# A graph layer and a gated expert mixture on one core: the prologue's TensorE bursts, parameters, last statistics and clearing put elsewhere

## The chip, the cores and the metric

The kernel runs on one core of one Trainium2 chip. The metric is the device time of that core in microseconds. The kernel before took 1459.45 us, the median of three runs (1459.07 to 1463.86).

## What is computed

`x` has 6250 rows (nodes) of 256, and there are 100000 edges `src`, `dst`, sorted by `dst`. First a graph layer on the normalised rows, then a mixture of eight three-layer experts, both added to `x`:

```python
def graph(Xe, src, dst, W_dis):                 # Xe = layernorm(x)
    q = Xe @ W_dis.T * 0.25                     # 16 columns a node
    E = sum(q[src] * q[dst], axis=-1)
    aij, rij = relu(E), relu(-E)
    A_sum, R_sum = segment_sum(aij, dst), segment_sum(rij, dst)
    XeA_sum = segment_sum(Xe[src] * aij[:, None], dst)
    return (XeA_sum + Xe * R_sum[:, None]) / (A_sum + R_sum + 0.01)[:, None]

def ffn(x, ...):                                # x = layernorm(x + graph)
    w = softmax(mean(x, axis=0) @ Wr + br)      # one batch: the mean is x itself
    h = relu(bn(x @ W1[e] + b1, g1, be1, m1, v1))
    h = relu(bn(h @ W2[e] + b2, g2, be2, m2, v2))
    return sum over e of w[e] * (h @ Wo[e] + bo)
```

## The kernel before, in words

The work has two stages with a barrier of all engines between them (the end of the first `nc.Block`; the instructions of the barrier carry line L134).

The **prologue** (L244 to L722) normalises the 49 blocks of 128 rows, multiplies them by q's weights, stores rows and q in a table in DRAM (`xn_table`), and works out from the sorted edges which 256 edges and which block each of 440 steps handles. The blocks come in nine chunks `CHUNK` = 4, 4, 8, 8, 8, 8, 4, 4, 1, numbered 0 to 8, and TensorE and ScalarE go through them in 25 pairs of blocks, `PAIRS`, u = 0 to 24: chunk 0 has pairs 0 and 1, chunk 1 pairs 2 and 3, chunk 2 pairs 4 to 7, chunk 3 pairs 8 to 11, chunk 4 pairs 12 to 15, chunk 5 pairs 16 to 19, chunk 6 pairs 20 and 21, chunk 7 pairs 22 and 23, chunk 8 pair 24. `XC` is 5, `TC` is 4 (selections), `SEL` is 18, `HW` is 15. Every engine's order is written out by hand, with semaphores between them:

- **SyncE** issues the loads of x by chunk (L253), of the edges, of the ten parameter vectors (L280) and of 15 expert weights (`load_raw`, L268, into the front of `acc`), then the stores of the low parts of these weights (`store_low`, L259), and after VectorE's `evac` the stores of the steps (L294) and of the turned rows (L299, L300) and the first two broadcasts of them into `hot_t` (L303).
- **GpSimd** makes constants, splits the 15 weights (L338, L340), waits for all table stores (L343) and for the first part of q (`q_split`), and then issues the first batch of eight gathers (L131) from the table.
- **ScalarE** normalises a pair (L397), takes roots of the variances (`deviations`, L369, placed by the table `AT`), copies turned pairs out of PSUM (`turned`, L375), scales the scores into the rows (`scores`, L381) and stores chunks of the table (L385). At the end it clears part of `acc` (L419).
- **TensorE** starts with dense matmuls on ones (`active`, L429) whose result nobody reads, turns q's weights (L434), and then for each pair: a matmul on ones of 256 columns (L470; for the first pair of chunks 2, 3 and 4 two of 512, L468), the transposes of the pair (`turn`, L477), and the scores of the pair before it (`score`, L490). Among them stand the prefix sums of the edges (L446, L447, at u = 9) and the turning of the parameters (L441, at u = 11). After pair 17 it waits for `bn_var`, because the parameters lie in a bank that the selections use, and then each of the pairs 18 to 21 is followed by one `selection` (L453). `rows_turned` (L460) comes last.
- **VectorE** takes the statistics of a chunk (`statistics`, L537 to L543) and their inverse (`inverse`, L548, L549), works out the steps (L563 to L588), builds the four selections (L598, L600), copies the parameters out of PSUM (L607, L609, `bn_var`), splits q in three bf16 parts (`split_q`, L615 to L619, first for chunks 0 to 4, later for the rest), waits for the fourth selection (`sel_used`), and then runs the chain L634 to L660 that ends with `evac`. Behind it come the biases and batch-norm factors (L667 to L676), the copies of the turned rows (L680), the second `split_q`, and two clearings of `acc` (L685, L688). `acc` is 12642 columns wide: the first 7680 (`X_AT`) hold the raw weights until their low parts are stored, the next part holds x of chunks 5 to 8 until the table has it.

The **main stage** then runs 110 batches of four steps over the engines, with the experts of 16 groups of rows beside them, in slots; its lines (L801 and up) are not touched.

## Time and profile before

| | |
|---|---|
| median of the timed runs | 1459.45 us (1459.07 to 1463.86) |
| the profiled execution | 1466.18 us, of which the span from first to last instruction is 1464.1 us |
| mean granted clock of TensorE | 0.970 of full speed |
| busy share of the span | TensorE 95%, VectorE 80%, ScalarE 74%, GpSimd 62% |
| the prologue | 0 to 102.6 us of the span |

Times below are microseconds from the start of the span. A row of the timeline gives start, duration, engine, line and operation, what is written and read, the count of merged instructions, and in brackets the idle time before it and what ended it. PE is TensorE, DVE VectorE, ACT ScalarE, POOL GpSimd, SP SyncE; a q behind the name is the engine's sequencer or DMA queue. The granted clock is a share of 2.4 GHz: 1.00 is 2.4, 0.50 is 1.2 GHz.

### The profile page before, as it was taken

The numbers are of one execution on the slowest core, as the hardware profiler recorded it, in microseconds if no ns is written. First come the engines' busy times: TensorE is split into PE (matmuls) and PEld (weight loads), VectorE is DVE, ScalarE is ACT, GpSimd is POOL, SyncE is SP. The second block draws the span as 40 slices with busy tenths as digits, with TensorE's granted clock in tenths as the row PEclk, the third lists the DMA queues.
The fourth block names the chain that finished last, engine by engine and source line by source line (L and its number), as shares of the span: only waits on it lengthen the run. The fifth ranks groups of instructions, "written<-read, shape, count | busy, mean of one in ns | idle before, by whom it ended". The sixth has DMA issues, their size and how long they took to land.

```text
span 1464.1 us, 29616 instructions
## 1 busy us (share of the span) xinstructions
PE 1385.8 (95%) x9046; PEld 1293.2 (88%) x9046; DVE 1171.3 (80%) x3194; ACT 1077.5 (74%) x2199; POOL 906.0 (62%) x942
## 2 busy tenths in 40 slices
PE   8835989999999999999999999999999999999998
PEld 6733878999999999999999999999999999999997
DVE  6666777888888888888888888888888888666664
ACT  5433767777778778787787878778877777677776
POOL 5537777777777777777777777777777775000000
PEclk9757899999999999999999999999999999999999
DMA  9758767676677777777777676767676767344444
GB/s 302 266 158 272 226 208 231 205 239 212 213 232 220 233 217 233 221 225 218 223 225 229 216 232 212 233 194 248 206 239 211 240 208 223 98 130 134 136 124 130
DMA packets 176995, 308.32 MB, mean 211 GB/s; under 512 B 40330, under 2 KB 79174, under 8 KB 176838
## 3 DMA queue, kind: packets, MB, share of 16 engines
q1 hardware_dynamic: 128182, 176.96, 37.3%
q0 software_dynamic: 42240, 122.61, 29.0%
q10 hardware_dynamic: 6416, 6.82, 1.3%
q8 instruction: 79, 1.29, 0.4%
q14 instruction: 78, 0.64, 0.1%
HBM read 285.64 MB, written 20.64 MB: 209 GB/s over the span
## 4 chain that ended last, share of the span: by engine, by line
PE 79%; DVE 5%; issue 3%; POOL 2%; ACT 2%; DMA 1%; DVEq 0%; ACTq 0%; POOLq 0%
PE bank L922 23%; PE bank L927 11%; PE bank L928 11%; PE bank L929 11%; PE bank L971 6%; PE bank L972 6%; PE bank L973 6%; POOL rows L131 2%; PE bank L991 1%; PE bank L912 1%; ACT h_f L1086 1%; PE bank L984 1%; DVE acc L1222 1%; DMA rows<-xn_table,step 1%; DVE acc L1321 1%
## 5 line engine op out<-in xcount | busy, mean ns | idle before, releaser
L131 POOL DMA_INDIRECT rows<-xn_table,step x880 | 866.6, 985 | 305.1 <-issue 281.0
L1086 ACT ACTIVATE h_f<-bank,bn_c,bn_s 128x384 f32<-128x384 f32 (+1 forms) x544 | 356.3, 655 | 193.5 <-PE bank L929 191.3
L922 PE MATMUL bank<-rows,hot 128*128 128x258 f32 x1760 | 428.9, 388 | 10.0 <-issue 10.0
L1069 ACT ACTIVATE rows<-rows 128x256 f32<-128x256 f32 x880 | 376.2, 497 | 82.9 <-DVE rows L1201 81.8
L922 PEld LDWEIGHTS bank<-rows,hot 128*128 128x128 f32 x1760 | 335.2, 193 | 51.1 <-issue 11.5
L1304 DVE TENSOR_TENSOR h_lo<-h_f,h_hi 128x384 fp32r<-128x384 f32 (+1 forms) x272 | 146.5, 542 | 159.0 <-ACT h_hi L1101 157.3
L971 PE MATMUL bank<-wh,h_hi 128*128 128x256 f32 x784 | 244.9, 312 | 10.1 <-issue 10.1
L972 PE MATMUL bank<-wh,h_lo 128*128 128x256 f32 x784 | 220.9, 282 | 0.0
L973 PE MATMUL bank<-wl,h_hi 128*128 128x256 f32 x784 | 219.6, 280 | 0.0
L1222 DVE TENSOR_TENSOR acc<-acc,bank 128x258 f32 x440 | 182.7, 415 | 12.9 <-PE bank L922 11.4
L1207 DVE TENSOR_TENSOR hot<-iota,step 128x256 f32<-128x256 f32 x440 | 183.3, 417 | 0.0
L927 PE MATMUL bank<-h_hi,wh 128*128 128x384 f32 (+1 forms) x544 | 181.4, 334 | 0.3
L927 PE MATMUL bank<-xh,wh 128*128 128x384 f32 (+1 forms) x544 | 180.7, 332 | 0.0
L928 PE MATMUL bank<-xl,wh 128*128 128x384 f32 (+1 forms) x544 | 180.2, 331 | 0.0
L929 PE MATMUL bank<-xh,wl 128*128 128x384 f32 (+1 forms) x544 | 179.9, 331 | 0.0
L929 PE MATMUL bank<-h_hi,wl 128*128 128x384 f32 (+1 forms) x544 | 179.7, 330 | 0.0
L928 PE MATMUL bank<-h_lo,wh 128*128 128x384 f32 (+1 forms) x544 | 179.7, 330 | 0.0
L1299 DVE TENSOR_TENSOR h_lo<-h_f,h_hi 128x384 fp32r<-128x384 f32 (+1 forms) x272 | 139.6, 542 | 41.1 <-ACT h_hi L1095 23.9
L1321 DVE SCALAR_TENSOR_TENSOR acc<-bank,gate,acc 128x256 f32<-128x256 f32 x392 | 165.4, 475 | 5.5 <-PE bank L973 3.6
L971 PEld LDWEIGHTS bank<-wh,h_hi 128*128 128x128 f32 x784 | 148.5, 189 | 16.7 <-issue 14.3
L1095 ACT CAST h_hi<-h_f 128x384 fp32r<-128x384 f32 (+1 forms) x272 | 135.9, 500 | 23.5
L1101 ACT CAST h_hi<-h_f 128x384 fp32r<-128x384 f32 (+1 forms) x272 | 136.0, 500 | 23.4
(181 smaller groups left out, 1913.7 us busy)
## 6 DMA issues: line engine op xcount, KB each, us to landing
wl<-wl_rows SPq DMA_DIRECT2D x408, 256.0 KB, 3.7
hot_t<-dst_rows SPq DMA_DIRECT2D x110, 256.0 KB
rows<-xn_table,step POOLq DMA_INDIRECT x880
xt_f<-xn_table SPq DMA_DIRECT2D x15, 384.0 KB
xg<-in_x SPq DMA_DIRECT2D x15, 384.0 KB
out<-acc SPq DMA_DIRECT2D x15, 384.0 KB
wl_rows<-acc SPq DMA_DIRECT2D x15, 256.0 KB, 4.8
xn_table<-rows ACTq DMA_DIRECT2D x3, 1088.0 KB, 11.1
```

The costliest lines, as they stand in the source:

```text
L131: pool.indirect_dma_start(out=rows[:, r, s, :], out_offset=None, in_=table_ap, in_offset=bass.IndirectOffsetOnAxis(ap=step[:, r, s:s + 1], ...
L922: mm = M(prod[s % 2][:, 0:MW], hot[:, s, h, :], rows[:, k % RING, s * H + h, 0:MW], start=(h == 0), stop=(h == H - 1))
L927: M(out_, a, hi, start=first, stop=False)
L928: M(out_, a, lo, start=False, stop=False)
L929: return M(out_, b, hi, start=False, stop=last)
L971: M(to(j), hi, wh[:, 2 * NE + e, rhs], start=(k == 0 and j % 2 == 0), stop=False, skip_group_check=True)
L972: M(to(j), lo, wh[:, 2 * NE + e, rhs], start=False, stop=False, skip_group_check=True)
L973: mm = M(to(j), hi, wl[:, 2, e % 2, rhs], start=False, stop=(k == KC - 1), skip_group_check=True)
L1069: A(rows[:, r, s, 0:D], rows[:, r, s, 0:D], ACT.Copy, scale=rows[:, r, s, D:D + 1]).then_inc(msg_ready, 1)
L1086: A(h_f[:, m, 0:T], zed[m][:, 0:T], ACT.Relu, bias=bn_c[:, layer, 2 * e + m:2 * e + m + 1], scale=bn_s[:, layer, 2 * e + m:2 * e + m + 1]) ...
L1207: V.tensor_tensor(hot[:, s], iota[:].unsqueeze(1).broadcast_to([P, H, P]), step_dst[:, k % RING, SUB + s * H:SUB + (s + 1) * H].unsqueeze( ...
L1222: V.tensor_tensor(a, a, prod[s % 2][:, 0:MW], ALU.add).then_inc(added, 1)
```

## The change

- TensorE's opening burst is `active(2)` instead of `active(5)`, and the turning of q's weights and the second `active(2)` stand behind it as before; the bursts at chunks 2, 3 and 4 give way to the one 256-column matmul that other pairs have; the parameters are turned at u = 7 instead of 11.
- VectorE copies the parameters (`bn_var`) behind `inverse(4)`; `inverse(2)` and `inverse(3)` go ahead of a reduce and of the arithmetic on blocks; `statistics(6)` and `inverse(6)` stand between the selections, `inverse(7)` and `inverse(8)` ahead of the first `split_q`; biases, batch-norm factors and a clearing of `acc[:, 0:X_AT]` (7680 columns) stand ahead of the wait for the fourth selection; the second `split_q` goes ahead of the row copies.
- `ZERO_AT` is now `X_AT` + 2560: ScalarE clears these 2560 columns (before, the first 5632), VectorE at the end the last 2402 (before, 2048 and 4962).
- ScalarE's roots for chunks 6, 7 and 8 come one pair later, the root of the batch-norm variance at u = 17 instead of 22.
- SyncE loads three more expert weights ahead of chunks 6 to 8.

```diff
--- before.py
+++ after.py
@@ -212,11 +212,11 @@
             high_a, low_a, low_out_a = sem("high_a"), sem("low_a"), sem("low_out_a")
             raw_a = [acc[:, n * KC * D:(n + 1) * KC * D] for n in range(HW)]
             X_AT = HW * KC * D
-            ZERO_AT = 11 * KC * D
             Q_AT = X_AT + (NB - XB * LC) * ROW
+            ZERO_AT = X_AT + 5 * KC * D
             x_end = acc[:, X_AT:Q_AT].rearrange("p (b r) -> p b r", r=ROW)
             q_left = [t[:].bitcast(F32).rearrange("p c e -> p (c e)")[:, 0:NB * Q].rearrange("p (b q) -> p b q", q=Q) for t in (dst_f, dst_i)]
-            assert Q_AT <= NB * MW
+            assert Q_AT <= NB * MW and ZERO_AT <= NB * MW
 
 
             PAIRS = [(c, i, min(2, CHUNK[c] - i)) for c in range(CH) for i in range(0, CHUNK[c], 2)]
@@ -281,10 +281,10 @@
                 load_x(4)
                 load_raw(0, 3)
                 load_x(5)
-                load_raw(3, 6)
+                load_raw(3, 9)
                 for c in range(6, CH):
                     load_x(c)
-                load_raw(6, HW)
+                load_raw(9, HW)
                 sp.dma_start(bo_sb[:], bo).then_inc(small_in, 16)
                 sp.dma_start(wr_sb[:], wr.rearrange("(k p) e -> p k e", p=P)).then_inc(small_in, 16)
                 sp.dma_start(br_sb[:], br.partition_broadcast(P)).then_inc(small_in, 16)
@@ -386,8 +386,9 @@
                                   chunk_of(c)).then_inc(table_out[c], 16)
 
 
-                AT = {0: (1,), 3: (2,), 7: (3,), 10: (4,), 14: (5,), 18: (6,), 20: (7, 8)}
+                AT = {0: (1,), 3: (2,), 7: (3,), 10: (4,), 14: (5,), 19: (6,), 21: (7, 8)}
                 assert sorted(sum(AT.values(), ())) == list(range(1, CH))
+                SPREAD = 17
                 deviations(0)
                 scored = None
                 for u, (c, i, n) in enumerate(PAIRS):
@@ -398,7 +399,7 @@
                     last.then_inc(xn_ready, 1)
                     for n in AT.get(u, ()):
                         deviations(n)
-                    if u == len(PAIRS) - 3:
+                    if u == SPREAD:
                         act.wait_ge(bn_var, 1)
                         A(bn_d[:], bn_v[:], ACT.Sqrt).then_inc(bn_sd, 1)
                     if scored is not None:
@@ -415,8 +416,10 @@
                 scores(CH - 1)
                 store_table(CH - 1)
 
-                act.wait_ge(low_out_a, 16 * HW)
-                A(acc[:, 0:ZERO_AT], ones[:, 0:1].broadcast_to([P, ZERO_AT]), ACT.Copy, scale=0.0).then_inc(zeroed, 1)
+                act.wait_ge(q_split, 2)
+                for c in range(XC, CH):
+                    act.wait_ge(table_out[c], 16)
+                A(acc[:, X_AT:ZERO_AT], ones[:, 0:1].broadcast_to([P, ZERO_AT - X_AT]), ACT.Copy, scale=0.0).then_inc(zeroed, 1)
 
             @block.tensor
             def _(pe):
@@ -428,7 +431,7 @@
                     for _ in range(n):
                         nc.tensor.matmul(bank[3][:], ones[:], ones[:, 0:1].broadcast_to([P, 512]), start=True, stop=True)
 
-                active(5)
+                active(2)
                 pe.wait_ge(wd_here, 16)
                 for k in range(KC):
                     mm = nc.tensor.transpose(bank[0][:, k * Q:(k + 1) * Q], wd_in[:, k * P:(k + 1) * P], ident[0:Q, 0:Q])
@@ -464,9 +467,7 @@
                 def turn(u):
                     c, i, n = PAIRS[u]
 
-                    if i == 0 and 2 <= c < XC:
-                        active(2)
-                    elif 1 <= u < SEL:
+                    if 1 <= u < SEL:
                         nc.tensor.matmul(bank[3][:, 0:256], ones[:], ones[:, 0:1].broadcast_to([P, 256]), start=True, stop=True)
                     pe.wait_ge(xn_ready, u + 1)
                     after(pe, xt_copied, u - 1)
@@ -497,10 +498,10 @@
                         turn(u)
                     if u >= 1:
                         score(u - 1)
+                    if u == 7:
+                        parameters()
                     if u == 9:
                         prefixes()
-                    if u == 11:
-                        parameters()
                     if u == SEL - 1:
                         pe.wait_ge(edges_f, 2)
                         pe.wait_ge(bn_var, 1)
@@ -564,16 +565,17 @@
                 link(V.tensor_scalar(dpos, end_f, 0.0, 2 * PAD, ALU.is_lt, ALU.mult))
                 link(V.tensor_tensor(dpos, dpos, end_f, ALU.add))
                 V.tensor_reduce(blk_i[:, 0, TC - 1:TC], dpos, AX.X, ALU.min)
+                inverse(2)
                 V.tensor_reduce(blk_i[:, 1, :], dst_i[:], AX.X, ALU.max)
-                inverse(2)
                 statistics(3)
-                link(V.tensor_reduce(blk_i[:, 0, 0:TC - 1], dst_i[:, 0:TC - 1, :], AX.X, ALU.min))
+                V.tensor_reduce(blk_i[:, 0, 0:TC - 1], dst_i[:, 0:TC - 1, :], AX.X, ALU.min)
+                inverse(3)
+                link(V.memset(dst_l[:], 0.0))
                 link(V.tensor_scalar(blk_j[:], blk_i[:], 7, None, ALU.arith_shift_right))
                 link(V.tensor_copy(blk_f[:], blk_j[:]))
                 link(V.tensor_scalar(blk_f[:, 1, :], blk_f[:, 1, :], -1.0, 1.0, ALU.max, ALU.add))
                 link(V.tensor_tensor(npair[:], blk_f[:, 1, :], blk_f[:, 0, :], ALU.subtract))
                 V.tensor_scalar(npair[:], npair[:], 0.0, None, ALU.max).then_inc(n_ready, 1)
-                inverse(3)
                 statistics(4)
 
                 dve.wait_ge(pref_done, 1)
@@ -587,26 +589,30 @@
                                        op0=ALU.add, op1=ALU.subtract).then_inc(dprime, 1)
                 link(V.tensor_tensor(t_en[:], t_st[:], npair[:], ALU.add))
                 inverse(4)
+                dve.wait_ge(part_done, 1)
+                link(V.tensor_copy(par[:].rearrange("p a b -> p (a b)"), bank[1][:, 0:160]))
+                pv = par[:].rearrange("p (l n) m -> p l n m", l=2)
+                V.tensor_scalar(bn_v[:], pv[:, :, 4, :], BN_EPS, None, ALU.add).then_inc(bn_var, 1)
                 statistics(5)
 
                 dve.wait_ge(consts, 5 + LIMITS)
                 for c in range(TC):
+                    if c == 1:
+                        inverse(5)
                     if c == 2:
-                        inverse(5)
+                        statistics(6)
+                    if c == 3:
+                        inverse(6)
                     if c >= 1:
                         dve.wait_ge(sel_ready, c)
                     link(V.scalar_tensor_tensor(out=below[:], in0=iota_s[:], scalar=t_en[:, c:c + 1], in1=ones[:, 0:1].broadcast_to([P, STEPS]),
                                                 op0=ALU.is_lt, op1=ALU.mult))
                     V.scalar_tensor_tensor(out=sels[:, c, :], in0=iota_s[:], scalar=t_st[:, c:c + 1], in1=below[:],
                                            op0=ALU.is_ge, op1=ALU.mult).then_inc(sel_ready, 1)
-                for c in range(XC + 1, CH):
+                for c in range(XC + 2, CH):
                     statistics(c)
-                inverse(XC + 1)
-
-                dve.wait_ge(part_done, 1)
-                link(V.tensor_copy(par[:].rearrange("p a b -> p (a b)"), bank[1][:, 0:160]))
-                pv = par[:].rearrange("p (l n) m -> p l n m", l=2)
-                V.tensor_scalar(bn_v[:], pv[:, :, 4, :], BN_EPS, None, ALU.add).then_inc(bn_var, 1)
+                for c in range(XC + 2, CH):
+                    inverse(c)
 
                 def split_q(b, q, done):
 
@@ -622,8 +628,20 @@
                 dve.wait_ge(edges_f, 2)
                 dve.wait_ge(q_copied, XC)
                 split_q(slice(0, XB * LC), rows[:].rearrange("p c b r -> p (c b) r")[:, :, D:ROW], 1)
-                for c in range(XC + 2, CH):
-                    inverse(c)
+
+                dve.wait_ge(small_in, 48)
+                link(V.memset(bo_s[:].bitcast(F32), 0.0))
+                link(V.tensor_copy(bo_s[0:NE], bo_sb[:]))
+                V.tensor_copy(bo_s[32:32 + NE], bo_s[0:NE].bitcast(F32))
+                V.tensor_tensor(bo_s[64:64 + NE], bo_sb[:], bo_s[0:NE].bitcast(F32), ALU.subtract)
+                dve.wait_ge(bn_sd, 1)
+                link(V.reciprocal(bn_v[:], bn_d[:]))
+                link(V.tensor_tensor(bn_s[:], pv[:, :, 1, :], bn_v[:], ALU.mult))
+                link(V.tensor_tensor(bn_c[:], pv[:, :, 0, :], pv[:, :, 3, :], ALU.subtract))
+                link(V.tensor_tensor(bn_c[:], bn_c[:], bn_s[:], ALU.mult))
+                V.tensor_tensor(bn_c[:], bn_c[:], pv[:, :, 2, :], ALU.add)
+                dve.wait_ge(low_out_a, 16 * HW)
+                V.memset(acc[:, 0:X_AT], 0.0)
 
                 dve.wait_ge(sel_used, TC)
                 steps_of = step_all[:].rearrange("p k (a s h) -> p k a s h", a=2, h=H)
@@ -663,29 +681,14 @@
                 for r in range(RING):
                     dve.sem_inc(step_in[r], 8)
 
-                dve.wait_ge(small_in, 48)
-                link(V.memset(bo_s[:].bitcast(F32), 0.0))
-                link(V.tensor_copy(bo_s[0:NE], bo_sb[:]))
-                V.tensor_copy(bo_s[32:32 + NE], bo_s[0:NE].bitcast(F32))
-                V.tensor_tensor(bo_s[64:64 + NE], bo_sb[:], bo_s[0:NE].bitcast(F32), ALU.subtract)
-                dve.wait_ge(bn_sd, 1)
-                link(V.reciprocal(bn_v[:], bn_d[:]))
-                link(V.tensor_tensor(bn_s[:], pv[:, :, 1, :], bn_v[:], ALU.mult))
-                link(V.tensor_tensor(bn_c[:], pv[:, :, 0, :], pv[:, :, 3, :], ALU.subtract))
-                link(V.tensor_tensor(bn_c[:], bn_c[:], bn_s[:], ALU.mult))
-                V.tensor_tensor(bn_c[:], bn_c[:], pv[:, :, 2, :], ALU.add)
-
+                dve.wait_ge(q_copied, CH)
+                split_q(slice(XB * LC, NB), x_end[:, :, D:ROW], 2)
                 for c in range(0, TC, 2):
                     dve.wait_ge(rowt_done, c + 2)
                     V.tensor_copy(rows_sb[:, c:c + 2, :], bank[c // 2][:].rearrange("p (c e) -> p c e", e=TE)).then_inc(rowt_copied, 1)
-                dve.wait_ge(q_copied, CH)
-                split_q(slice(XB * LC, NB), x_end[:, :, D:ROW], 2)
-
-                dve.wait_ge(low_out_a, 16 * HW)
-                V.memset(acc[:, ZERO_AT:X_AT], 0.0)
                 for c in range(XC, CH):
                     dve.wait_ge(table_out[c], 16)
-                link(V.memset(acc[:, X_AT:], 0.0))
+                link(V.memset(acc[:, ZERO_AT:], 0.0))
                 dve.wait_ge(zeroed, 1)
                 dve.sem_inc(g_used, 1)
 
```

## Rows read from the trace of the kernel before

**Rows 1.** The barrier's drains (L134): engine, operation, count, duration ns, start
```profile
L134 POOLq DRAIN  x1: 9077/9077/9077, 89.6 to 89.6; - x1
...
L134 SPq DRAIN  x1: 122/122/122, 94.2 to 94.2; - x1
L134 DVEq DRAIN  x1: 57/57/57, 102.4 to 102.4; - x1
```

**Rows 2.** Timeline of all engines, 60 to 106 us
```profile
63.41 1.09 ACT L397 ACTIVATE acc<-acc,shift,rstd 128x256 f32<-128x256 f32 x2
...
75.25 0.26 DVE L634 TENSOR_SCALAR step<-bank 128x16 int32<-128x16 f32 x2 [14.31 <-PE bank L453]
...
82.21 0.34 ACTq L385 DMA_DIRECT2D xn_table<-acc  x1
...
83.68 0.80 DVE L660 TENSOR_SCALAR dclamp<-dclamp,flag 128x440 f32<-128x440 f32 x2
...
85.00 0.27 DVE L667 MEMSET bo_s<- 72x256 f32 x1 [0.51 <-DVE dclamp L660]
...
85.61 1.17 POOL L131 DMA_INDIRECT rows<-xn_table,step  x1 [28.77 <-issue]
...
87.55 1.28 DVE L680 CAST rows_sb<-bank 128x512 bf16<-128x512 f32 x2
...
88.75 0.29 DVE L615 CAST q_parts<-acc 128x272 bf16<-128x272 f32 x1
...
94.18 4.19 DVE L688 MEMSET acc<- 128x4962 f32 x1 [0.98 <-issue]
```

**Rows 3.** Timeline of PE, 0 to 60 us
```profile
2.66 7.08 PE L429 MATMUL bank<-ones 128*128 128x512 f32 x10 [2.66 <-POOL tri L316]
...
19.34 1.97 PE L429 MATMUL bank<-ones 128*128 128x512 f32 x4
21.60 0.66 PE L477 MATMUL bank<-ident,rows 128*128 128x128 f32 x4 [0.29 <-ACT rows L397]
...
37.40 0.79 PE L441 MATMUL bank<-ident,par_in 16*128 16x16 f32 x10
38.12 3.43 PE L429 MATMUL bank<-ones 128*128 128x512 f32 x4
...
47.07 0.60 PE L477 MATMUL bank<-ident,rows 128*128 128x128 f32 x4
...
48.84 0.60 PE L477 MATMUL bank<-ident,acc 128*128 128x128 f32 x4
...
57.41 1.09 PE L477 MATMUL bank<-ident,acc 128*128 128x128 f32 x4 [5.27 <-DVE bn_v L609]
58.29 1.73 PE L490 MATMUL bank<-wd_t,xt 128*128 128x16 f32 x8
59.85 0.71 PE L453 MATMUL bank<-sels,src_r 128*128 128x440 f32 x1
```

**Rows 4.** Granted clock by stretch: length, PE busy (instructions), PEclk, DMA share, GB/s
```profile
39.00:40.00 1.00, 1.00 (x2) 0.50 1.08 389
...
42.00:43.00 1.00, 1.00 (x11) 1.00 1.14 359
...
76.00:77.00 1.00, 1.00 (x12) 0.97 0.00 0
```

**Rows 5.** The same for all engines: PE, PEld, DVE, ACT, POOL busy, clock, DMA
```profile
60.00:70.00 10.00, 10.00 (x39) 9.31 (x39) 0.59 (x5) 3.03 (x10) 0.00 (x0) 0.50 0.01 5
```

**Rows 6.** Timeline of DVE, 0 to 60 us
```profile
10.00 0.19 DVE L555 COPY wd_t<-bank 128x32 f32<-128x32 f32 x1 [2.55 <-PE bank L434]
...
20.02 0.19 DVE L548 RECIPROCAL rstd<-sd 128x8 f32<-128x8 f32 x1
...
57.22 0.42 DVE L615 CAST q_parts<-rows 128x512 bf16<-128x512 f32 x1
...
59.59 0.43 DVE L619 CAST q_parts<-dst_i 128x512 bf16<-128x512 f32 x1
```

## Prediction, made before the changed kernel ran

> **What bounds the kernel now.** The edits all lie in the prologue, which ends at a barrier; behind it one loop keeps TensorE nearly full, and nothing in that loop is edited. So I read where the barrier comes from and what holds each engine up to it, and carry the shift of the barrier 1:1 to the end. The drains ahead of the barrier say who came last [rows 1]: SyncE was through at 94.2, GpSimd at 89.6 + 9.08 = 98.7, VectorE at 102.4; the next stage begins at 102.6. VectorE is last, GpSimd has 3.7 us of slack.
>
> Backwards along VectorE [rows 2]: its last clearing (L688) ends at 94.18 + 4.19 = 98.37, 4.0 us before its drain (a value is read and a branch taken in between). Ahead of it stand the other clearing, the second split of q (L615, 88.75) and the copies of the turned rows (L680). All that hangs on L660, which ends at 84.5, and the chain from L634 (75.25) to there is 9.23 us. L634 waits for the fourth selection matmul. GpSimd's first gather (85.61) waits for the last table store, issued at 82.21, which waits for TensorE's last pairs. Both therefore hang on **TensorE's pairs** (turn, score, from pair 18 a selection too).
>
> Next I lay the granted clock beside TensorE's rows. Pairs follow each other every 1.77 us at the full clock (turn at 47.07 and 48.84) [rows 3]. At 52 TensorE stops: pair 17 is followed by the wait for bn_var, and it goes on at 57.41. In that pause the clock falls from 2.4 to 1.2 GHz (four transposes then take 1.09 instead of 0.60 us) [rows 3], and it stays there through the whole selection, until 76, although TensorE is busy 10.00 of 10.00 us in 60:70 [rows 4, 5]. A turn then takes 58.29 - 57.41 = 0.88, a score 59.85 - 58.29 = 1.56 [rows 3]; at the full clock a turn takes half, 0.44. The clock had been low once before, in 39:40, just behind the ten parameter transposes (37.40) and although the engine had not stopped; it came back by 42 after the dense burst L429 [rows 3, 4].
>
> **The change part by part.** I write t4, t18 for the start of the turn of pairs 4 and 18; before, 21.60 and 57.41 [rows 3].
>
> *Burst and q's weights.* Ten dense matmuls took 7.08 us from 2.66, and VectorE got q's weights only at 10.00 [rows 3, 6]. With four, at the low clock of 0.86 each (3.43 for four at 38.12), the weights are turned by about 6.5 and VectorE copies them behind its first statistics, at 7.5: 2.5 us earlier. inverse(2), at 20.02 before, gains these 2.5 and the 1.2 us reduce that now stands behind it, so about 16.3, less a little. t4 becomes 21.60 - 4.0 = 17.6.
>
> *Bursts at chunks 2, 3 and 4* (four 512-column matmuls: 2.3 us with the wait behind them at 19.34, 3.43 at 38.12) become a pair's own two 256-column ones. In TensorE's time that is a gain of 1.3, 1.3 and 2.6 us.
>
> *Parameters at pair 7, bn_v copied early.* The transposes cost 0.72 (37.40 to 38.12) wherever they stand. The wait for bn_var, 5.3 us long, is met at once: VectorE does the copy behind inverse(4), near 31. Late next at pairs 17 to 20 are the statistics of chunks 6 and 7, now between the selections; their data come three weight loads later. I cost this at nothing: TensorE's own pairs are later in the forecast.
>
> If the clock held, t18 would be 17.6 + 14 x 1.77 - 0.5 (no dummy ahead of 18) + 0.72 + 0.44 = 43.0 instead of 57.4. **Does it hold?** Here I choose. What kept it up between 9 and 38 was a TensorE that lagged behind its inputs, so that its own work and the bursts filled every stretch. Now it catches up by pair 1: it waits for the norms of pair 1 (9.8 to 10.8), for the copy behind ScalarE's wait for chunk 2's variance (14.9 to 15.3), and for inverse(2) (16.7 to 17.5), and the burst that stood in exactly this last hole (19.34) is gone. Between 14.5 and 18 are left one dummy, one full turn and one score. That is thinner than 35 to 38.5 before, ahead of the one fall without a pause [rows 3, 4]. So I take it that the clock falls near 18. Nor does it come back: pairs at the low clock are thinner than the selection stage, which was not lifted in 18 us [rows 4, 5].
>
> The Trainium skill, "TensorE: Matmul & The Clock Gate", Part 4, says that transposes do not count as busy in the same way and that the full clock does not engage for them. This speaks against the change, since after it transposes are much of what TensorE does; whether it holds here no row shows alone.
>
> Then the pairs cost 0.86 + 0.88 + 1.56 = 3.30 each: t5 = 17.6 + 0.44 + 1.56 + 0.86 = 20.5, t17 = 20.5 + 12 x 3.30 + 1.3 (parameters) + 0.9 (prefixes) = 62.2, **t18 = 64.7, 7.3 us later** than before. The bounds for the low-clock price of parameters and prefixes are 1.2 (full) and 2.4 (double); for the place of the fall, 16 to 20, one pair or 1.5 us either way.
>
> *GpSimd then.* First gather 85.61 + 7.3 = 92.9, and its drain ends 13.07 behind it, as before: 106.0.
>
> *VectorE then.* The order of its queue is new: statistics, inverse(7) and inverse(8) now stand ahead of the first split of q; behind come the bo and bn steps and the clearing of 7680 columns, all ahead of L634. ScalarE's norm of pair 21 ended at 64.5 [rows 2], so 71.8; two roots and the inverses 0.9, 72.7; split 2.8 (57.22 to the end of L619 at 60.02) [rows 6], bo and bn 2.55 (85.00 to 87.55), 78.05; clearing 7680 x 4.19/4962 = 6.5, 84.6. The selection ends at 75.25 + 7.3 = 82.55, so **the clearing is not fully in the gap** and costs 2.0. What is queued behind it is L634 and the whole chain to the barrier. Its wait for the weight stores costs nothing, as DMA is still from 60 on [rows 5]. L660 ends 84.6 + 9.23 = 93.8; 0.5; second split 2.2; row copies 1.3; table waits 1.0; clearing 2402 columns 2.0; 100.8, and 4.0 to its drain: 104.8. The tail behind L660 is 11.0 instead of 17.9, since bo, bn and 5278 columns left it. ScalarE's 2560 columns run beside the row copies.
>
> The Trainium skill, "VectorE: DVE Perf Modes", section "Zero memsets can be issued as uint32", gives a memset one cycle per element, and its table 0.96 GHz: an estimate of 8.0 us for the 7680 columns where the row gives 6.5. By it VectorE would drain near 106.7, 0.7 behind GpSimd, and the result were 0.7 higher.
>
> *SyncE.* It stores the steps at 93.9, the rows 4.4 later, and issues the broadcast of hot_t another 4.4 later, at 102.7 to 103.5; inside the others' time. Its landing may follow the barrier by a microsecond; GpSimd's gathers of batch 1 run meanwhile, so I cost it at nothing (bound: 2 us).
>
> Barrier: the later of 106.0 and 104.8, and 0.2: 106.2 against 102.6, **+3.6 us**. The profiled run took 1466.18 (span 1464.1), 6.7 more than the median of the timed ones; with the sum it would take 1469.8, the median 1459.45 + 3.6 = 1463.0. Equality lies where t18 is 3.7 us later than before: what the shorter VectorE tail gives is GpSimd's slack and no more.
>
> **Rivals.**
>
> *The clock holds through the selection.* For it: the rates of pairs at the full clock hold in 43 to 52 with one dummy a pair and no burst. Against it: the holes above. t18 = 43.0; the selection, 17.8 us at the low clock, takes about 9.5; VectorE is then bound by its clearing, which waits for the last weight stores, near 60 (DMA moves the same bytes). 60 + 6.5 + 9.23 + 7.0 + 4.0 + 0.2 = 87.0: -15.6, **1443.8**.
>
> *It falls, but late*, behind parameters and prefixes, as it did at 38. t9 = 17.6 + 5 x 1.77 + 0.72 = 27.2, then nine pairs of 3.30, less 0.86, plus 0.9: t18 = 56.9. GpSimd 85.1 + 13.1 = 98.2, VectorE (again held 2.0 by its clearing) 97.0; 98.4: -4.2, **1455.2**. A clock that comes back inside the selection gives about the same.
>
> *Slower: the short burst does not lift the clock by pair 1* (the narrow turning of q's weights parts it in two), or it falls at once. Place: 7 to 11 us. Price: three more pairs at 3.30, t4 = 10.8 + 9.9 = 20.7, 3.1 later: +6.7, **1466.1**. It decides from the point where more than three pairs ahead of 4 run low; for it speaks that ten matmuls in 7.08 us means six or seven at the low clock; against, that the eight without a long pause last till 9.
>
> **How the numbers follow.** The forecast (fall near 18, kept) 0.48, with its own range 1459.5 to 1467; the slower rival 0.12; the late fall 0.17; the clock that holds 0.23. 0.3% is 4.4 us, about what a measurement of this kernel can tell from no change: below 1455.1 counts as faster, above 1463.8 as slower. The forecast stands 0.8 under the upper bound: 0.27 of its 0.48 within, 0.19 above, 0.02 below. The slower rival is above but for 0.01; the late fall is half below and half within; the holding clock is below. Together faster 0.34, within 0.36, slower 0.30. Leaving out no more than 2 in 10 needs both ends: 1443 to 1468.
>
> **What would show each step.** Turn of pair 4 near 17.6 and q's copy at 7.5; no pause of TensorE at pair 17; granted clock at the low level in 20:60 (forecast), full there (first rival), low from 28 (second), low in 8:12 (third); pairs 3.3 apart; t18 at 64.7; the clearing of 7680 columns ending after the fourth selection; GpSimd's drain last and the barrier at 106. The prediction is wrong if the clock is full at 30, and its sum is wrong if the stage behind the barrier doesn't just shift.

## The result, and the profile after

| | before | after |
|---|---|---|
| median of the timed runs | 1459.26 us (1455.41 to 1463.86, 4 runs) | 1472.36 us (1470.51 to 1474.80, 4 runs) |
| the profiled execution | 1466.18 us, span 1464.1 | 1472.06 us, span 1470.0 |
| mean granted clock | 0.970 | 0.960 |
| the last drain ahead of the barrier | 102.4 us | 109.8 us |

The ratio is 1.0096, with a 95% interval of 1.0072 to 1.012: the change makes the kernel slower by 13 us, where 3.6 us were forecast, and the time lies 4.4 us above the range.

The page of the kernel after: the span, and TensorE's granted clock in forty slices of 37 us.

```profile
span 1470.0 us, 29595 instructions
...
PEclk7567799999999999999999999999999999999999
```

The second slice, 37 to 74 us, is at 5, the low level nearly to its end. The drains of the barrier (L134), in the form of [rows 1]:

```profile
L134 POOLq DRAIN  x1: 5839/5839/5839, 99.1 to 99.1; - x1
...
L134 DVEq DRAIN  x1: 57/57/57, 109.8 to 109.8; - x1
```

GpSimd is through at 99.1 + 5.84 = 104.9, VectorE at 109.8: VectorE is last, as before, and now by 4.9 us where it was 3.7 [rows 1]. The barrier moved by 109.8 - 102.4 = 7.4 us, the span by 5.9. How this goes with a median that moved by 13 is the subject of the first experiment.

Clock by stretch, all engines after; the columns are length, PE, PEld, DVE, ACT and POOL busy, the clock, DMA share and GB/s as in [rows 5]:

```profile
10.00:20.00 10.00, 7.98 (x55) 6.70 (x53) 9.34 (x32) 6.93 (x16) 5.56 (x2) 0.93 0.82 256
20.00:30.00 10.00, 10.00 (x42) 9.14 (x43) 8.02 (x29) 5.60 (x13) 5.57 (x6) 0.50 1.06 368
...
60.00:70.00 10.00, 10.00 (x44) 9.39 (x44) 2.62 (x8) 5.45 (x13) 0.00 (x0) 0.50 0.32 111
70.00:80.00 10.00, 10.00 (x62) 9.38 (x61) 6.83 (x28) 4.96 (x12) 0.00 (x0) 0.84 0.28 96
```

The clock is full while the first pairs run, low from 19 on, and comes back behind 70. The fall and the return, in stretches of one microsecond (length, PE busy, clock, DMA share, GB/s):

```profile
17.00:18.00 1.00, 0.22 (x1) 1.00 1.00 322
18.00:19.00 1.00, 0.78 (x6) 0.79 1.06 373
72.00:73.00 1.00, 1.00 (x7) 0.50 0.00 0
73.00:74.00 1.00, 1.00 (x8) 0.91 0.00 0
```

TensorE's timeline shows the hole and what stood ahead of it:

```profile
15.62 1.06 PE L491 MATMUL bank<-wd_t,xt 128*128 128x16 f32 x8 [0.64 <-ACT xt L375]
16.54 0.68 PE L471 MATMUL bank<-ones 128*128 128x256 f32 x2
18.22 0.82 PE L478 MATMUL bank<-ident,rows 128*128 128x128 f32 x4 [1.00 <-ACT rows L398]
18.83 1.75 PE L491 MATMUL bank<-wd_t,xt 128*128 128x16 f32 x8
20.41 1.20 PE L471 MATMUL bank<-ones 128*128 128x256 f32 x2
...
66.93 1.09 PE L478 MATMUL bank<-ident,acc 128*128 128x128 f32 x4
```

Pair 4 (18.22) comes 3.4 us earlier than in [rows 3], behind a wait of 1.00 us for its norms; the score in front of that wait takes 1.06 us, the next one 1.75. From there on nothing lifts the clock for 54 us (18.6 to 73), though the engine is busy 10.00 of 10.00. Pair 18 (66.93) comes 9.5 us later than before. And VectorE at the end of the prologue:

```profile
80.04 0.19 DVE L642 TENSOR_TENSOR bn_c<-bn_c,par 128x32 f32<-128x32 f32 x1
81.78 6.46 DVE L644 MEMSET acc<- 128x7680 f32 x1 [1.55 <-issue]
88.16 0.18 DVE L652 TENSOR_SCALAR step<-bank 128x16 int32<-128x16 f32 x2
...
97.29 0.79 DVE L678 TENSOR_SCALAR dclamp<-dclamp,flag 128x440 f32<-128x440 f32 x2
...
102.51 2.06 DVE L691 MEMSET acc<- 128x2402 f32 x1 [0.45 <-issue]
```

L652 (the step chain's first line, L634 before) doesn't wait for TensorE, whose fourth selection had ended at 79.03 + 0.36 = 79.4, but for VectorE's own queue: the chain starts 88.16 - 79.4 = 8.8 us behind the selection. The bn steps, which end at 80.23, make 0.8 us of this; the other 8.0 are the clearing and the 1.55 us ahead of it. GpSimd's first gather comes next:

```profile
89.33 1.17 POOL L131 DMA_INDIRECT rows<-xn_table,step  x1 [34.84 <-DVEq L655]
```

### The profile page after: what moved, and what is told of

Its sections match the earlier page's. It is cut to its first block, busy times and chain, and to the rows that moved or that the text cites. A ratio compares the mean times of both kernels' runs of the same rounds, so it can differ in the third digit from the quotient of the medians.

```text
span 1470.0 us, 29595 instructions
## 1 busy us (share of the span) xinstructions
PE 1393.5 (95%) x9034; PEld 1304.7 (89%) x9034; DVE 1173.1 (80%) x3195; ACT 1074.5 (73%) x2199; POOL 907.9 (62%) x942
## 4 chain that ended last, share of the span: by engine, by line
PE 79%; DVE 4%; POOL 4%; issue 3%; ACT 2%; DMA 1%; DVEq 0%; ACTq 0%; POOLq 0%
PE bank L925 24%; PE bank L930 11%; PE bank L931 11%; PE bank L932 11%; PE bank L974 6%; PE bank L975 6%; PE bank L976 6%; POOL rows L131 4%; PE bank L915 1%; PE bank L994 1%; PE bank L987 1%; ACT h_f L1089 1%; DMA rows<-xn_table,step 1%; DVE acc L1225 1%; PE bank L1011 0%
## 5 line engine op out<-in xcount | busy, mean ns | idle before, releaser
L925 PEld LDWEIGHTS bank<-rows,hot 128*128 128x128 f32 x1760 | 334.6, 193 | 50.7 <-issue 11.3
```

What stands on the lines that cost most here:

```text
L925: mm = M(prod[s % 2][:, 0:MW], hot[:, s, h, :], rows[:, k % RING, s * H + h, 0:MW], start=(h == 0), stop=(h == H - 1))
```

## The experiments

Two theories were set against each other. **The clock (A)**: the bursts of chunks 2 to 4 kept TensorE's clock up, and their removal alone gives the loss. **The order (B)**: VectorE's new order, with 6.5 us of clearing ahead of the step chain, gives the loss, or a good part of it. No experiment leaves any part of the computation out.

### How typical is the profile of before?

`b0_before_again` is the kernel before, unchanged. (The kernel before was also timed beside every other experiment, and each ratio is against those runs.)

> The kernel before once more, unchanged, for a second profiled execution. Theory A (the profiled execution of before was itself one whose granted clock fell oftener than in its timed runs): this profile comes out nearer to the median 1459.3, with a barrier some us earlier than 102.6 or a shorter stretch at the low clock. Rival B (the stage behind the barrier differs from run to run): barrier again at 102.6 +- 0.5 and the spread of several us arises behind it.

Measured: 1458.72 us (1455.62 to 1464.44, 10 runs), ratio 0.9993 (0.997 to 1.0015). The profiled execution has a span of 1454.0, ten less than the one of the front. Its clock by stretch, all engines:

```profile
30.00:40.00 10.00, 10.00 (x76) 8.45 (x74) 7.87 (x30) 6.67 (x16) 6.33 (x8) 1.00 1.09 374
...
50.00:60.00 10.00, 4.64 (x19) 4.38 (x20) 9.56 (x31) 3.54 (x9) 8.82 (x9) 0.52 0.90 332
60.00:70.00 10.00, 10.00 (x73) 9.46 (x72) 2.85 (x11) 5.81 (x14) 0.00 (x0) 0.97 0.41 140
```

The start of its step chain and its last drain:

```profile
67.42 0.26 DVE L634 TENSOR_SCALAR step<-bank 128x16 int32<-128x16 f32 x2 [6.58 <-PE bank L453]
```

```profile
L134 DVEq DRAIN  x1: 58/58/58, 94.6 to 94.6; - x1
```

The fall at 38 that [rows 4] show is not there, and after the pause for `bn_var` the clock comes back at 60, inside the selection, where the first execution stayed low until 76 [rows 4, 5]. L634 starts at 67.42 instead of 75.25 [rows 2], and VectorE drains 7.8 us earlier (102.4 - 94.6). So the same kernel, with the same order, has a prologue of 94.6 or of 102.4 us, and the profile from which the forecast was made is one of the slowest executions of it: of 88 timed ones, 1454.46 to 1473.19 us, four took as long or longer. Against this second one, the change costs 109.8 - 94.6 = 15.2 us at the barrier and 16.0 in the span. Behind the barrier 1360.0 and 1454.0 - 94.8 = 1359.2 us are left, so only 0.8 us comes from there. The second profile, at 1456.05 us, lies 3.2 under the median in its turn: a middling execution of before would stand between the two.

### The bursts, taken out of before and put back into after

`b2_no_bursts`, on the kernel before:

```diff
-                    if i == 0 and 2 <= c < XC:
-                        active(2)
-                    elif 1 <= u < SEL:
+                    if 1 <= u < SEL:
```

> The kernel before with only the bursts at chunks 2, 3 and 4 taken away. Theory A: the clock falls in the hole ahead of pair 4 (near 21) and stays at the low level until the selection is done; pair 18 near 68 instead of 57.4, time 8 to 12 us over before. Rival B (order on VectorE is what costs): without the bursts 3 to 5 us faster than before, since TensorE has less to do.

`a1_bursts_back` is the reverse, on the kernel after.

> The changed kernel with the bursts at chunks 2, 3 and 4 restored, nothing else. Theory A (the loss is the low clock from 18.6 to 73): the clock stays up over the chunks, the turn of pair 18 comes at 46 to 50 instead of 66.9, the clearing on VectorE (which waits for the weight stores, near 57.5) then ends near 64 and the barrier lies near 86: 20 us or more under the changed kernel, 1447 to 1452. Rival B (the loss is the clearing and the new order of VectorE): pair 18 may come earlier but the time stays within 4 us of the changed kernel, 1468 or more. Rival C (the clock falls anyway, at the wait of pair 4 or behind the parameters): pair 18 later than 60, 1462 to 1470.

Measured: `b2_no_bursts` 1473.05 us (1469.85 to 1476.76, 6 runs), ratio 1.0098 (1.0066 to 1.013). `a1_bursts_back` 1453.09 us (1450.5 to 1457.27, 10 runs), ratio 0.9954 (0.9936 to 0.9973). Clock of TensorE by stretch without the bursts, in the form of [rows 4]:

```profile
20.00:30.00 10.00, 8.42 (x37) 0.58 1.06 359
...
60.00:70.00 10.00, 10.00 (x43) 0.50 0.13 46
```

and with the bursts in the kernel after:

```profile
10.00:20.00 10.00, 8.52 (x59) 1.00 0.84 257
...
50.00:60.00 10.00, 8.82 (x63) 1.00 1.06 393
```

Three lines of the diff alone give the loss of the whole change (1.0098 against 1.0096), by the same road: low from the first hole behind 20 us until the selection. Put back into the kernel after, they turn the loss into a gain of 0.46% with the clock full from 10 to 60. Theory A holds in so far as the loss needs nothing of the new order. In `a1_bursts_back` the clearing is the next thing:

```profile
58.83 0.36 PE L456 MATMUL bank<-sels,t_fs 128*128 128x440 f32 x1
```

```profile
64.15 6.46 DVE L646 MEMSET acc<- 128x7680 f32 x1 [1.75 <-issue]
...
70.53 0.19 DVE L654 TENSOR_SCALAR step<-bank 128x16 int32<-128x16 f32 x2
```

The fourth selection had ended at 58.83 + 0.36 = 59.2 (the expectation of `a4_bursts_and_act` below takes the third, which ended at 55.4, for the last), and the chain starts 11.3 us later, behind the clearing. This is what the prediction said of a clock that holds, "VectorE is then bound by its clearing", but the reason that it gave, the weight stores, is not the one: VectorE's own queue (the first split of q, bo and bn) was done only at 62.4, and the 1.75 us behind it are hardly more than the 1.55 of the kernel after, where nothing had moved on the DMA engines from 59 to 64 and the stores had long landed. So the stores cost at most 0.2 us here; when they landed, the view doesn't show.

### Which burst, or how much filling?

`a8_burst_chunk2` and `a9_burst_chunk4` put one burst back each, `a5_open_burst_back` the longer opening alone:

```diff
-                    if 1 <= u < SEL:
+                    if i == 0 and c == 2:        # a9: c == 4
+                        active(2)
+                    elif 1 <= u < SEL:
```
```diff
-                active(2)                        # a5
+                active(5)
                 pe.wait_ge(wd_here, 16)
```

> The changed kernel with the burst at chunk 2 alone restored, where TensorE waits for inverse(2). Theory A (the clock fell in that hole and only the hole matters): it stays up or falls only behind the parameters at pair 7: 1453 if it holds to the end, 1462 to 1465 if it falls near 28. Rival (each burst is needed in its own right, since plain pairs do not hold the clock): low from about 24 at the latest, 1465 or more.

> The changed kernel with the burst at chunk 4 alone restored, so that it comes when the clock is already low. Theory A (once low, pairs do not lift it, but dense matmuls do): low from 18.6 to about 51, full from the burst on through the selection; pair 18 near 61 instead of 66.9, time 5 to 9 us under the changed kernel, 1463 to 1467. Rival (the clock would not come back, or falls again at once): within 2 us of the changed kernel.

> The changed kernel with only the opening burst back at its old length, bursts at the chunks still gone. Theory A (the thin stretch is made by the missing burst at chunk 2 and TensorE having caught up): TensorE lags till pair 3, the hole ahead of pair 4 is still open, the clock falls by 25 and stays low: 1468 to 1474, as without the burst. Rival (the shortened opening burst is what loses the clock): it stays up, 1450 to 1456.

`a6_dummy_512` has no burst, but twice the idle columns ahead of each pair:

```diff
-                        nc.tensor.matmul(bank[3][:, 0:256], ones[:], ones[:, 0:1].broadcast_to([P, 256]), start=True, stop=True)
+                        active(1)
```

> The changed kernel with each pair's idle matmul twice as wide (512 columns instead of 256), no bursts. Theory A (pairs are too thin for the full clock where they wait): the doubled matmul fills the waits of the first pairs and the clock stays up in most executions; each pair then costs 2.2 instead of 1.77 us, pair 18 near 49, time 1452 to 1458. Rival (what counts is the burst, not the filling): the clock falls as before and each pair costs 4.3 us, 1480 or more.

| | median us (range, runs) | ratio (95%) |
|---|---|---|
| burst at chunk 2 | 1460.07 (1451.91 to 1469.03, 10) | 0.9997 (0.9968 to 1.0026) |
| burst at chunk 4 | 1460.84 (1453.82 to 1473.40, 10) | 1.0028 (0.9989 to 1.0067) |
| longer opening | 1463.16 (1453.35 to 1472.82, 10) | 1.0027 (0.9995 to 1.0059) |
| 512 idle columns for each pair | 1454.11 (1451.85 to 1454.91, 6) | 0.9947 (0.9928 to 0.9965) |

The profiled execution of `a8_burst_chunk2`, 1469.03 us, clock by stretch: here the clock fell at 13, ahead of the burst and of the hole at pair 4; the burst (18.78, 3.76 us long) brings it back, and it falls again near 30, behind the parameters.

```profile
10.00:20.00 10.00, 8.72 (x42) 0.67 0.93 287
20.00:30.00 10.00, 10.00 (x62) 0.82 1.07 363
30.00:40.00 10.00, 10.00 (x47) 0.52 1.10 345
```

`a9_burst_chunk4`, 1460.30 us: low from 17, and lifted by the burst at 46.54, of which the first of these rows still shows the low clock.

```profile
40.00:50.00 10.00, 10.00 (x32) 0.50 1.07 388
50.00:60.00 10.00, 10.00 (x76) 0.95 0.77 279
```

`a5_open_burst_back`, 1471.96 us: full to 21, then low until the selection, as without it.

```profile
20.00:30.00 10.00, 9.55 (x42) 0.55 1.06 358
```

`a6_dummy_512`, 1454.64 us, the clock, and two of its idle matmuls in TensorE's timeline:

```profile
10.00:20.00 10.00, 9.10 (x56) 1.00 0.79 247
...
50.00:60.00 10.00, 8.75 (x65) 0.98 1.03 384
```

```profile
41.12 1.11 PE L432 MATMUL bank<-ones 128*128 128x512 f32 x2
...
43.31 1.11 PE L432 MATMUL bank<-ones 128*128 128x512 f32 x2
```

One burst of any kind gives back some 9 to 12 us in the median, but with a wide spread: executions of one kernel lie 17 to 20 us apart, and the short ones have the higher mean clock (in `a8_burst_chunk2` 1451.91 us at 0.975, 1469.03 at 0.962). The spread is not the price of leaving bursts out: the kernel before, with all of its bursts, spread over 19 us. The expectation for the longer opening, 1468 to 1474, met its slower executions and missed the median. Nor is the hole at pair 4 the only one: with the short opening the clock fell at 13 in `a8_burst_chunk2` and at 17 in `a9_burst_chunk4`, ahead of pair 4, where with the long one it held to 21. The wider idle matmul costs more of TensorE's time than the bursts ever did (pairs 2.19 us apart instead of 1.77), and its spread, 3 us over six executions, is the narrowest of all. Yet VectorE drains at 93.1, for 91.6 with the bursts back: at the full clock most of the extra idle work is hidden, since the clearing is what the step chain waits for (it begins at 65.45 for 64.15), and what it seems to buy, as far as six executions show, is a clock that no longer hangs on one hole.

### The clearing

`a3_clear_on_act` moves the clearing of 7680 columns from VectorE to ScalarE, in the kernel after; `a4_bursts_and_act` does so with the bursts back.

```diff
-                dve.wait_ge(low_out_a, 16 * HW)
-                V.memset(acc[:, 0:X_AT], 0.0)
...
+                act.wait_ge(low_out_a, 16 * HW)
+                A(acc[:, 0:X_AT], ones[:, 0:1].broadcast_to([P, X_AT]), ACT.Copy, scale=0.0).then_inc(zeroed, 1)
                 act.wait_ge(q_split, 2)
...
-                dve.wait_ge(zeroed, 1)
+                dve.wait_ge(zeroed, 2)
```

> The changed kernel with its clearing of 7680 columns taken from VectorE's queue and done by ScalarE behind its last table store; TensorE's order as changed. Theory A (low clock is most of the loss, the clearing ahead of L652 is a second part): L652 starts near 80.5 instead of 88.2, then GpSimd's first gather at 89.3 (last table store) is next: barrier 102 to 105 instead of 110, 1465 to 1468. Rival B (the clearing is the whole loss): 1460 or less. Rival C (it is covered): 1471 or more.

> Both: the bursts at chunks 2, 3 and 4 restored and the clearing of 7680 columns done by ScalarE. Theory A: with the clock up the selection ends near 55.5 and the chain to evac can start at 62.5, behind the bn steps, instead of 70.5; the last table store and GpSimd's drain are next: barrier 82 to 86 instead of 91.7, 6 to 9 us under the kernel with the bursts alone, 1444 to 1448. Rival (ScalarE's clearing waits for the weight stores and then for 6.7 us, and its end holds the barrier): no gain, 1452 to 1455.

`b3_clear_in_gap` does the change's step on the kernel before: VectorE clears the 7680 columns ahead of its wait for the fourth selection, and the rest is divided as in the change.

> The kernel before with only the clearing of 7680 columns put into VectorE's gap (and the last parts divided as in the change). Theory A (the clearing starts when the weight stores are out, near 62 to 64, and ends near 70): in executions in which the selection ends before that (66 when the clock is up) it holds the chain by 3 to 5 us and gives back 4 in the tail; within 3 us of before, 1456 to 1462. Rival (the gap covers it): 4 us or more under before. Rival (as in the changed kernel, it costs 8): 1463 or more.

`a3_clear_on_act`: four executions, 1465.94, 1465.55, 1466.18 and 1443.36 us, too far apart for a ratio. In the first of them, with the clock as low as in the kernel after (0.50 in 20 to 70), the step chain starts at

```profile
80.56 0.25 DVE L652 TENSOR_SCALAR step<-bank 128x16 int32<-128x16 f32 x2
```

and VectorE drains at 100.3 instead of 109.8. The last is then GpSimd, at 93.6 + 9.94 = 103.5. With both at the low clock, the clearing on VectorE costs 6.1 us of the span (1470.0 against 1463.9, one execution of each). So theory B has a share in the kernel after. That the other moves give as much back is inferred from the time of `b2_no_bursts`, which has none of them and comes out alike; no run shows it by itself. The fourth execution, at 1443.36 us and a mean clock of 0.981, is what this kernel gives with a higher clock; no profile was taken of it.

`a4_bursts_and_act`: 1452.26 us (1444.17 to 1472.98, 11 runs), ratio, over all but the slowest, 0.9937 (0.9905 to 0.9968). Three executions lie where they were expected (1444 to 1448), the median above. The profiled execution is the slowest, 1472.98; it shows what the bursts can't do:

```profile
17.30 3.76 PE L434 MATMUL bank<-ones 128*128 128x512 f32 x4
...
34.78 3.78 PE L434 MATMUL bank<-ones 128*128 128x512 f32 x4
...
51.87 3.76 PE L434 MATMUL bank<-ones 128*128 128x512 f32 x4
```

All three ran at the low clock, and 20 to 80 stayed at 0.50. A burst of the same length lifted the clock in `a8_burst_chunk2` and `a9_burst_chunk4`. So a burst is a chance of the clock's return, not a guarantee. This is one execution and an outlier, but the kernel before, with its bursts, has two like it, 1471.83 us at a mean clock of 0.959 and 1473.19 at 0.960.

`b3_clear_in_gap`: 1457.31 us (1449.50 to 1464.36, 10 runs), ratio 0.9969 (0.9937 to 1.0), so a gain isn't clear of the noise. With the pause at pair 17 still there, the clearing does lie in the gap:

```profile
63.48 6.46 DVE L631 MEMSET acc<- 128x7680 f32 x1 [3.29 <-issue]
...
70.32 0.26 DVE L639 TENSOR_SCALAR step<-bank 128x16 int32<-128x16 f32 x2 [0.38 <-PE bank L455]
```

L639 waits 0.38 us for TensorE and for nothing of VectorE's. That is all the room there is: where the clock holds, as in `b0_before_again`, the chain could start at 67.42, and a clearing that ends at 69.94, as here, would hold it by some 2.5 us, an estimate from the two profiles. (VectorE had been idle since 60.19; the 3.29 us ahead of the clearing are twice those of the kernel after, so here the stores are the likely cause, which the view doesn't name.) The step is right where the selection ends late for a reason that VectorE doesn't share. In the kernel after the gap is filled by statistics, inverses and the bn steps first, and the clearing begins 2.4 us after the selection ended.

### The parameters

`b1_params_early`, on the kernel before: the parameters turned at pair 7, and their copy and `bn_v` behind `inverse(4)`.

```diff
+                    if u == 7:
+                        parameters()
                     if u == 9:
                         prefixes()
-                    if u == 11:
-                        parameters()
```

> The kernel before with only the parameters turned at pair 7 and copied behind inverse(4), so that the wait for bn_var at pair 17 goes. Theory A: no pause at 52, the clock stays up through the selection, the fourth selection ends near 62 instead of 75, and with the old tail the barrier lies near 90: 10 to 13 us under before, 1446 to 1450. Rival B (the statistics of chunks 6 and 7 are late next, or the transposes between pairs 7 and 8 lower the clock): within 3 us of before.

Measured: 1456.12 us (1452.78 to 1460.87, 10 runs), ratio 0.9972 (0.9951 to 0.9993). The expected 1446 to 1450 was missed; the gain is about 4 us. TensorE's timeline says why:

```profile
54.64 1.68 PE L490 MATMUL bank<-wd_t,xt 128*128 128x16 f32 x7 [2.89 <-ACT xt L375]
```

The wait for `bn_var` is gone, but TensorE waits 2.31 us at 47.56 and 2.89 here for ScalarE, and ScalarE waits for VectorE:

```profile
46.42 1.09 ACT L397 ACTIVATE acc<-acc,shift,rstd 128x256 f32<-128x256 f32 x2 [3.12 <-DVE shift L549]
...
53.54 0.20 ACT L369 ACTIVATE sd<-var 128x4 f32<-128x4 f32 x1 [2.67 <-DVE var L543]
```

The first is the inverse of chunk 5, which stands between the selections VectorE builds; the second the statistics of chunk 6, which stand behind them in the kernel before. The change moves both ahead, and that is the other half of this step. The clock fell in the second pause (0.66 in 50 to 60).

### The version with the best median

`c3_fill_first_pairs` takes the change with the three bursts back, the clearing on ScalarE as above, and the wider idle matmul where the hole is, at pairs 1 to 3:

```diff
-                        nc.tensor.matmul(bank[3][:, 0:256], ones[:], ones[:, 0:1].broadcast_to([P, 256]), start=True, stop=True)
+                        active(1) if u < 4 else nc.tensor.matmul(bank[3][:, 0:256], ones[:], ones[:, 0:1].broadcast_to([P, 256]), start=True, stop=True)
```

> Bursts restored, clearing on ScalarE, and the idle matmul of pairs 1 to 3 twice as wide, in waits that TensorE has there anyway. Theory A (the executions over 1450 of the kernel with bursts and clearing on ScalarE are those whose clock fell between 11 and 17): fewer such, median 1444 to 1449, highest under 1460. Rival (those executions have another cause): median 1452, highest up to 1473 again.

Measured: 1447.64 us (1444.68 to 1454.78, 5 runs), ratio 0.9911 (0.988 to 0.9943), better than both kernels. Its clock, and its drains:

```profile
10.00:20.00 10.00, 8.95 (x40) 0.67 0.84 273
20.00:30.00 10.00, 10.00 (x58) 0.82 1.05 352
30.00:40.00 10.00, 10.00 (x76) 1.00 1.10 348
```

```profile
L134 POOLq DRAIN  x1: 9014/9014/9014, 78.0 to 78.0; - x1
...
L134 DVEq DRAIN  x1: 57/57/57, 85.7 to 85.7; - x1
```

The clock did fall early, at 13, in spite of the wider matmuls, and came back by 30. So what these matmuls do isn't shown: the interval overlaps that of `a4_bursts_and_act`, and only the absence of an execution near 1470, in five, speaks for them. VectorE is through at 85.7 and GpSimd at 78.0 + 9.01 = 87.0: the two ends have met, and the next microsecond has to come off both.

## Why the prediction was wrong, point by point

- **The mechanism, right but for its end.** The prediction chose "the clock falls near 18", in the hole ahead of pair 4 where the burst had stood, and "nor does it come back" while pairs run. It fell at 18.6, and stayed low for 54 us. q's copy came at 7.33 (7.5 forecast), pair 4 at 18.22 (17.6). TensorE's wait for `bn_var` was gone and the clearing wasn't fully in the gap, as said. "Kept" through the selection missed: the clock came back at 73, between the first and the second of the four selections.
- **The failed step that cost the most: the base.** "The profiled run took 1466.18, 6.7 more than the median of the timed ones; with the sum it would take 1469.8, the median 1459.45 + 3.6." The profiled execution of after took 1472.06, 2.3 over that sum. But it is a typical one of its kernel, whose median is 1472.36, while the profiled one of before stood 6.7 to 6.9 above its median. The difference was carried over as if it lay outside the argument. Most of it lay in the very stretch argued about: of the 10.1 us of span between the two profiles of before, 7.8 lie ahead of the barrier, and there the first had lost the clock at 38 and through the selection, the second only from the pause to 60. The low clock was thus priced from a state that was already half low: 3.6 us forecast and 7.4 measured at the barrier, where against the second profile it is 15.2. Of the 9.4 us by which the median was missed, 7.0 are this and 2.3 the sum, which was short by 3.8 at the barrier (7.4 for 3.6) and had 1.5 given back behind it (1464.1 - 102.6 = 1361.5 before, 1470.0 - 110.0 = 1360.0 after).
- **The term for the clearing, mis-sized.** "Costs 2.0", the lateness of the chain behind the selection, measured 8.8, of which 8.0 are the clearing's and 0.8 the bn steps'. Its duration was right (6.46 for 6.5). Its start was forecast at 78.05 and was 81.78: t18 was 2.2 late, and 1.55 us of issue stood ahead of it. And the selection's end came at 79.4 instead of 82.55, as the clock returned inside it. `a3_clear_on_act` confirms the place: without it the chain starts 7.6 us earlier. (The tail lost 2048 + 4962 - 2402 = 4608 columns of clearing, not the 5278 written; the sum goes by the 2402 that stay and isn't touched.)
- **The pair at the low clock, mis-sized.** 3.30 us forecast, 3.4 measured: the idle matmul stands for 1.0 of a pair, not 0.86. Over the pairs from 5 to 17 this makes 1.3 of the 2.2 us by which t18 (66.93 for 64.7) was missed; pair 4 makes 0.3 and t4 0.6.
- **The drains.** 4.0 us from the last clearing to the drain, as in before, measured 109.8 - 104.57 = 5.2. With the clearing this put VectorE last and not GpSimd. GpSimd came at 104.9 for 106.0, but by two misses that nearly cancel: its first gather began at 89.33 for 92.9, as the last pairs ran at the full clock, and the end of its drain came 15.6 us behind that for 13.07. The prediction also left a wait out: that gather needs the chain's first line too (`step_in`, L655). Here this came together with the last table store, issued at 85.92 and 3.4 us ahead of the gather, as in before (82.21 and 85.61). In `a1_bursts_back` it did hold GpSimd: the last store was issued at 65.71, and the gather began only at 71.70, behind the clearing.
- **The first rival's price, too low where its case came up.** A clock that holds was priced at 1443.8 us for the change as it stands. With the bursts back and so the clock held, `a1_bursts_back` took 1453.09: its barrier came at 91.8 for the 87.0 forecast, since the clearing began at 64.15 and not at 60, for the queue ahead of it and not for the stores. That kernel has the bursts besides, so it isn't quite the rival's. The 1443.36 of `a3_clear_on_act` comes from a kernel whose clearing lies elsewhere, and is no confirmation of that sum.
- **The other rivals, not met in this execution.** The short opening did lift the clock: the first pairs ran at the full level, and the score at 15.62 took 1.06 us. The late fall behind parameters is what `a8_burst_chunk2` shows once the hole at pair 4 is filled (low again from 30). And the early fall of the third rival did come in other kernels with the same short opening, at 13 in `a8_burst_chunk2` and `c3_fill_first_pairs`.
- **The range, too narrow above.** Its upper end, 1468, let the clock's price vary only from what the one profile showed. All executions of after lay over it.
- **What was cited.** The Trainium skill, "TensorE: Matmul & The Clock Gate", Part 4, was cited for transposes that don't count towards the full clock. `a6_dummy_512` kept the full clock from 10 to 50 with four transposes in each pair, but it has idle matmuls between them; no run has transposes without these, so the rule wasn't tried by itself. The estimate of 8.0 us for 7680 columns, worked out from the Trainium skill, "VectorE: DVE Perf Modes", section "Zero memsets can be issued as uint32", is contradicted by the row: 6.46.

## What to carry to other kernels

Take the base profile more than once before pricing a change of the clock: where the profiled execution lies off the median, find the stretch in which it does, since that may be the stretch the change is about. Idle matmuls that look superfluous are priced by what their removal leaves in the thinnest hole, and many small ones, one ahead of each pair, held the clock in all six executions here, where a few bursts at chunk borders didn't always. Work moved into a gap must end before the gap does in the execution with the fast engine too, and ahead of a chain that others wait for it goes to an engine that nobody waits for.

## What the runs showed that was not expected

- A busy TensorE at the low clock stays there: 10.00 of 10.00 busy for 40 us and more at 0.50, in the kernel after, `b2_no_bursts` and `a5_open_burst_back` alike. Busy time doesn't tell whether the clock will come back. Which part of a pair is the reason wasn't tried.
- The same burst, 3.76 us at the low clock, lifted it at 18.78 and at 46.54 in two kernels and at none of three places in a third; what decides stays open.
- Executions of one unchanged kernel lie 19 us apart (before, 88 of them), 20 (burst at chunk 4) and 29 (`a4_bursts_and_act`), and they go with the mean clock: 1450.5 us at 0.978 and 1457.27 at 0.969 in `a1_bursts_back`, 1443.36 at 0.981 and 1465.55 at 0.961 in `a3_clear_on_act`.
- Ahead of VectorE's clearing stand 1.55 to 1.75 us of issue where its DMA wait is long met or nearly so: an instruction behind such a wait wasn't free even then. Without the wait and the clearing, in `a3_clear_on_act`, the chain follows the bn steps at once.
- A clearing of 7680 columns takes 6.46 us on VectorE (0.84 ns a column) and 6.60 on ScalarE (`c3_fill_first_pairs`).
